# Reordering the hand-over to the second layer: mask products, statistics, an early aggregate and one transfer

### What does this kernel compute?

```python
# layer 0
n = _gn(x)
FQ = abs(inverse FFT of the few lowest frequencies of floor(255 * (|n| - min) / range))
q = conv1x1(FQ, Wq, bq);  v = conv1x1(n, Wv, bv)
mask = maximum over the rows of q, seen as (B*H, C*W)   # the softmax over a batch of one is 1
mask = mask repeated for every row, reshaped to x
x = x + (v + v * mask)
# layer 1
x = x + conv3x3(_gn(x), weight_matrix, padding=1)
```

### What does the change do?

In the last triple VectorE carries out all three mask products ahead of the statistics of the second chunk of the triple before. ScalarE writes the mean and the scaled variance of the early tuple; VectorE keeps its count, takes the last three statistics behind it and waits for ScalarE's two entries only before the closing aggregate. The transfer that adds x to the third chunk of the next to last triple, the last such transfer, is issued by GpSimd ahead of the weight work of that step.

```diff
--- before.py
+++ after.py
@@ -242,6 +242,8 @@
         sums_x = fb("sums_x", [P, 3, len(ACT_LOADS)])
         mv = fb("mv", [P, HALVES, 2])
         gn_t = fb("gn_t", [P, 8, HALVES])
+        early = stats[:, :, RCH - MEMBERS - 1, 3:6]
+        early_n = float((RCH - MEMBERS) * RC)
         first_bias = fb("first_bias", [P, HALVES])
         pre = fb("pre", [P, 2, TR, HALVES * W])
         ext = fb("ext", [P, 2, LOADS])
@@ -303,6 +305,7 @@
         s_wscaled, s_wexact, s_whi, s_wlo = (sem(n) for n in (
             "weight_scaled", "weight_exact", "weight_hi", "weight_lo"))
         s_zero, s_halo, s_xc = sem("zeros_ready"), sem("halo_ready"), sem("chunk_rows_ready")
+        s_agg, s_early = sem("first_chunks_aggregated"), sem("first_chunks_tuple")
         s_pre, s_pre_scaled = sem("first_rows_summed"), sem("first_rows_scaled")
         s_bias6, s_first_hi, s_first_v, s_first_lo = (sem(n) for n in (
             "first_bias", "first_hi_half", "first_v_half", "first_lo_half"))
@@ -449,9 +452,12 @@
                     if tables:
                         pool.wait_ge(s_field, 3 * i + j + 1)
                         table(i + 1, j)
+                    final = i == TRIPLES - 1 and j == MEMBERS - 1
+                    if before and final:
+                        residual(i - 1, j)
                     if units:
                         weights((MEMBERS * i + j) // WSTEPS, (MEMBERS * i + j) % WSTEPS)
-                    if before:
+                    if before and not final:
                         residual(i - 1, j)
                     if i == TRIPLES - 1 and j < 2:
                         first_rows(j, (2, 0)[j])
@@ -620,6 +626,9 @@
                 spread(TRIPLES - 1, j, last_rep[j], last=True)
             act.wait_ge(s_pre, 2)
             act.activation(pre[:, 1], pre[:, 1], ACT.Copy, scale=-4.0).then_inc(s_pre_scaled, 1)
+            act.wait_ge(s_agg, 1)
+            act.activation(early[:, :, 1], mv[:, :, 0], ACT.Copy).then_inc(s_early, 1)
+            act.activation(early[:, :, 2], mv[:, :, 1], ACT.Copy, scale=early_n).then_inc(s_early, 1)
             std(3, 0, 2)
             act.wait_ge(s_zero, 3)
             act.wait_ge(s_pre, 3)
@@ -1054,21 +1063,21 @@
             with dve.Fori(2, TRIPLES - 1) as i:
                 triple(i)
             triple(TRIPLES - 1, last=True)
-            x1_stats(TRIPLES - 2, 1)
             for j in range(MEMBERS):
                 gain(TRIPLES - 1, j, last_mask_ps[j])
+            x1_stats(TRIPLES - 2, 1)
             x1_stats(TRIPLES - 2, 2)
 
             dve.wait_ge(s_stat2, 2 * (RCH - MEMBERS))
             for a in range(HALVES):
                 ins = dve.bn_aggr(mv[:, a, :], stats[:, a, 0:RCH - MEMBERS].rearrange("p c s -> p (c s)"))
-            step(ins)
-            early = stats[:, :, RCH - MEMBERS - 1, 3:6]
-            mark(dve.memset(early[:, :, 0], float((RCH - MEMBERS) * RC)))
-            mark(dve.tensor_copy(early[:, :, 1], mv[:, :, 0]))
-            step(dve.tensor_scalar(early[:, :, 2], mv[:, :, 1], float((RCH - MEMBERS) * RC), None, ALU.mult))
+            ins.then_inc(s_agg, 1)
+            dve.wait_ge(s_agg, 1)
+            mark(dve.memset(early[:, :, 0], early_n))
             for j in range(MEMBERS):
                 x1_stats(TRIPLES - 1, j, last=True)
+            dve.wait_ge(s_early, 2)
+            dve.wait_ge(dve_step, steps[0])
             dve.wait_ge(s_stat2, 2 * RCH)
             group_norm(1, 2, 0, 2, 2 * MEMBERS + 1, 2 * (RCH - MEMBERS) - 1)
```

### What does the profiler show before the change?

How to read it: one execution, slowest core, us unless ns; L and a number is a source line. 1 busy time by engine, 2 the same in 40 slices (tenths; PEclk the granted TensorE clock), 3 DMA queues, 4 the chain that set the end, 5 groups by cost and what they waited for, 6 DMA issues and landing times.

```text
span 490.9 us, 6824 instructions
## 1 busy us (share of the span) xinstructions
PE 428.7 (87%) x2198; PEld 363.5 (74%) x2198; DVE 377.8 (77%) x626; ACT 219.9 (45%) x320; POOL 115.2 (23%) x148
## 2 busy tenths in 40 slices
PE   0066999998999999996169999999999999999994
PEld 0022444665677777774069999999999999999994
DVE  5689997656368999997879994894895886786760
ACT  1358537764688888886035213312411511421200
POOL 1164000000539988999600000000000000000000
PEclk9997899999999999999569999999999999999999
DMA  8953000114318888888200011002003003003003
GB/s 337 414 220 73 0 0 2 32 32 115 86 27 168 163 164 152 152 162 183 37 0 2 0 77 53 1 9 120 0 0 128 0 0 129 0 0 128 0 0 128
DMA packets 14438, 40.41 MB, mean 82 GB/s; under 512 B 1364, under 2 KB 8151, under 8 KB 14295
## 3 DMA queue, kind: packets, MB, share of 16 engines
q0 software_dynamic: 8400, 15.34, 16.6%
q1 hardware_dynamic: 6022, 24.89, 13.1%
HBM read 30.79 MB, written 9.44 MB: 82 GB/s over the span
## 4 chain that ended last, share of the span: by engine, by line
PE 64%; DVE 11%; ACT 10%; issue 5%; DMA 5%; POOL 2%; SPq 1%; DVEq 1%; ACTq 0%; POOLq 0%
PE psum L849 46%; PE psum L723 11%; DVE scratch L997 3%; DMA xn<-x 3%; ACT scratch L567 2%; ACT psum L558 2%; ACT scratch L561 2%; PE psum L822 2%; PE psum L705 2%; DVE stats L1031 2%; PE psum L716 2%; DMA value<-x 1%; DMA table_ring<-inverse 1%; DVE value L1023 1%; ACT u_w L570 1%
## 5 line engine op out<-in xcount | busy, mean ns | idle before, releaser
L849 PE MATMUL psum<-v_ring,u_w 128*128 128x384 f32 x1260 | 226.5, 342 | 0.0
L849 PEld LDWEIGHTS psum<-v_ring,u_w 128*128 128x128 f32 x1260 | 226.3, 188 | 0.0
L657 ACT ACTIVATE v_ring<-v_buf 128x768 fp32r<-128x768 f32 x35 | 29.6, 847 | 102.1 <-PE psum L849 94.4
L777 PE MATMUL psum<-wq_sb,scratch 128*128 128x256 f32 x288 | 72.8, 383 | 1.3 <-ACT scratch L567 1.3
L777 PEld LDWEIGHTS psum<-wq_sb,scratch 128*128 128x128 f32 x288 | 49.5, 190 | 13.7 <-DVE class_max L1006 1.4
L723 PE MATMUL psum<-xn,scratch 128*128 128x512 f32 (+1 forms) x120 | 56.9, 622 | 2.3 <-ACT value L529 2.3
L1109 DVE TENSOR_TENSOR v_ring<-v_buf,v_ring 128x768 fp32r<-128x768 f32 x35 | 33.4, 954 | 21.2 <-ACT v_ring L657 21.2
L723 PEld LDWEIGHTS psum<-xn,scratch 128*128 128x128 f32 x120 | 22.9, 199 | 27.2 <-issue 27.0
L923 DVE TENSOR_REDUCE ext<-xn (+1 forms) x24 | 40.1, 1744 | 0.9 <-POOL xn L385 0.6
L388 POOL DMA_DIRECT2D table_ring<-inverse x24 | 20.3, 847 | 85.6 <-PE psum L766 85.2
L997 DVE TENSOR_TENSOR scratch<-scratch,psum 128x768 f32<-128x768 f32 x24 | 22.8, 951 | 19.8 <-ACT scratch L561 15.2
(11 more groups left out here) (113 smaller groups left out, 597.7 us busy)
## 6 DMA issues: line engine op xcount, KB each, us to landing
xn<-x SPq DMA_DIRECT2D x12, 768.0 KB, 12.0
out<-value SPq DMA_DIRECT2D x6, 1536.0 KB, 5.2
value<-x POOLq DMA_DIRECT2D x21, 384.0 KB, 5.5
table_ring<-inverse POOLq DMA_DIRECT2D x24, 288.0 KB, 5.4
region_w<-wconv SPq DMA_DIRECT2D x6, 384.0 KB, 3.3
region_w<-forward SPq DMA_DIRECT2D x1, 1728.0 KB, 19.7
scratch<-x SPq DMA_DIRECT2D x3, 384.0 KB, 5.7
scratch<-wvT SPq DMA_DIRECT2D x1, 256.0 KB, 11.4
```

The costliest lines, as they stand in the source:

```text
L657: act.activation(split_part(p, 0), transformed(p), ACT.Copy).then_inc(s_hi, 1)
L777: pe.matmul(query_ps[:, d], fq[:, j, a, d * P:(d + 1) * P], wq_sb[:, a, :], start=a == 0, stop=False)
L849: last = pe.matmul(product(p, m).rearrange("p t w -> p (t w)"), u_w[:, n, p, wl, m * P:(m + 1) * P], v_ring[:, p % VS, vl, :, n // 3, n % ...
```

### How fast was the old version?

| | before |
|---|---|
| time, median of 3 runs (lowest, highest) | 494.33 us (490.83, 494.84) |
| the profiled execution: its time, its span | 492.71 us, 490.9 us |
| TensorE matmul, busy | 428.7 us (87%) |
| VectorE, busy | 377.8 us (77%) |
| ScalarE, busy | 219.9 us (45%) |
| GpSimd, busy | 115.2 us (23%) |
| last query product ends (L779) | 228.21 us |
| closing aggregate of the second group norm starts (L875) | 244.36 us |
| first convolution products start (L822) | 249.91 us |

### Faster or slower?

Faster: a run takes 0.7% less time than it did.

| | before | changed |
|---|---|---|
| time, median of 10 runs (lowest, highest) | 493.24 us (490.83, 494.84) | 489.27 us (487.93, 492.08) |
| ratio, 95% interval | | 0.993 (0.9906 to 0.9953) |
| the profiled execution: its time, its span | 492.71 us, 490.9 us | 491.03 us, 489.2 us |
| last query product ends | 228.21 us | 228.94 us |
| closing aggregate starts | 244.36 us | 242.17 us |

The kernel became 0.7% faster; by the interval that is 2.3 to 4.6 us of 493.24. In the two profiled executions the hand-over is 2.92 us shorter. Their spans differ by only 1.7 us, because the changed one reached the hand-over 0.73 us later and its first convolution products took 0.53 us longer. The kernel before has ten runs here, with a median of 493.24 us; the three runs that the forecast started from had 494.33 us.

What follows compares the result with a forecast made beforehand. TensorE waits on a thin chain between the last query product and the convolution; the last statistics would start at 238.6 instead of 241.47, so 494.33 - 2.9 = 491.4 us, range 488.7 to 493.9.

Steps and rivals of the forecast that it cites:

- an earlier end of the early aggregate: VectorE between last query product and convolution: early aggregate would end at 238.4 instead of 239.87.
- Mask products ahead of the statistics: VectorE, last triple: first two products fit into the wait for a transfer until 233.99, third ends near 235.05.
- The last transfer has to keep up: GpSimd, ahead of weight work: starts about 1.3 us earlier, must land by 236.1; otherwise 1.5 us of gain remain.
- The additions on GpSimd: GpSimd, hand-over: additions start near 234.4 after the weight work, end near 239.7, ahead of last statistics pair at 240.5.
- The tuple: Early aggregate to last statistics: 1.60 us of three small writes and waits shrink to about 0.15 us.
- The way to slower: First 36 convolution products: TensorE's clock returns later, 12.9 us instead of 8.28, time 496 us; slower by over 1%: 0.05.

### Why was the prediction right, and which step in it was misread?

**The main cause.** The change made the kernel 0.7% faster (493.24 to 489.27 us, ratio 0.993, interval 0.9906 to 0.9953) because the stretch in which TensorE waits between the last query product and the convolution, the hand-over, became 2.92 us shorter, 18.78 us instead of 21.70 us in the profiled executions. The part without which nothing was gained is that VectorE no longer copies two elements while GpSimd is adding. With the new order and the early transfer kept but the tuple (count, mean and scaled variance of the first 21 chunks) written by VectorE again, the hand-over took 21.87 us and the kernel the time of before (ratio 1.0008, interval 0.998 to 1.0036). Of the 2.92 us the first convolution products gave 0.53 us back, so the profiled pair accounts for 2.4 us. The interval of the times, 2.3 to 4.6 us, holds that; the 1.1 us by which its middle (3.5 us) exceeds it is not explained by any run.

**The size of the forecast: near, from a high start.** The forecast was 494.33 - 2.9 = 491.4 us, and 489.27 us was measured. Of these 2.1 us, 1.1 us are the start: ten runs of the kernel before have a median of 493.24 us. The gain of 2.9 us was forecast as 1.5 us from an earlier end of the early aggregate (the one over the first 21 chunks) and 1.45 us from the tuple. Measured from the last query product, the early aggregate ended 1.46 us earlier, and the gap behind it shrank by 1.56 us (1.60 to 0.04 us); 0.11 us more passed between the last statistics and the closing aggregate.

**Mask products ahead of the statistics: right.** The prediction was that VectorE had held the products back behind statistics that wait for a transfer. It put the end of the early aggregate at 238.4, which is 10.2 us behind the last query product of the profile before (228.21); in the changed kernel it ended at 239.14, 10.20 us behind its own (228.94). With that order alone undone VectorE waited 2.38 us for the transfer again and the hand-over took 20.10 us, 1.32 us more; the kernel then took 491.33 us beside 492.52 us of the kernel before.

**The last transfer has to keep up: right, with a size off.** It was predicted to start 1.3 us earlier and to leave 1.5 us of the gain if it landed late. It started 0.99 us earlier relative to the last query product and was not waited for; with its place alone undone VectorE waited 1.09 us and 1.91 us of the gain remained (a hand-over of 19.79 us). So this move, which removes no wait that the profile of before shows, is needed: the earlier products made the transfer the next thing waited for.

**The additions on GpSimd: right.** GpSimd's three additions of x had waited for the first mask product; they were predicted to start at the end of its weight work instead and to end ahead of the last pair of statistics. They started at 234.37, with no wait noted (the last record of the weight work ends at 235.04, inside the first addition's), and ended at 240.29; the last pair of statistics did not wait for them.

**The tuple: the size held, its reading did not.** The prediction took the 1.60 us between early aggregate and last statistics as the price of three small writes and their waits, which moving two of them to ScalarE reduces to 0.15 us (0.04 us measured). But the writes by themselves are not what costs. The copy, one of the three, took 1.46 us before, 3.08 us with the new order and the tuple on VectorE, and 1.38 us when in that kernel GpSimd was also kept from starting anything behind its additions. In each of the three it ended 0.03 us after the record of a GpSimd addition or sum: at 241.37 after 241.34, at 239.57 after 239.54, at 237.75 after 237.72. The copy and GpSimd's next instruction in the kernel before, from its timeline:

```profile
239.91 1.46 DVE L1068 COPY stats<-mv 128x2 f32<-128x2 f32 x1
...
241.29 1.81 POOL L491 TENSOR_TENSOR pre<-pre 128x768 f32<-128x768 f32 x1
```

Its chain of waits shows most of that time as issue, that is, as time for which the profile names nothing that was waited for:

```profile
238.56 1.31 DVE mv L1064 x2
...
239.99 1.29 issue
...
241.47 2.87 DVE stats L1031 x6
```

The Trainium skill's page "SBUF — State Buffer", section "SBUF: two separate sides", says that VectorE and GpSimd share a pair of ports under an exclusive lock, held for a whole instruction, and counts a float32 copy within SBUF among the operations that need it. This case's traces agree: the copy of 128x2 elements came free only with the end of a GpSimd instruction, whereas the memset beside it took 0.06 us and the statistics their usual 0.5 us each. The same page of the Trainium skill, in the same section, names a VectorE instruction with two SBUF inputs beside a GpSimd instruction that reads SBUF as another such case. The traces agree on one instance: the small product that ended with GpSimd's delayed sum took 0.49 us, where it otherwise took 0.16 us.

**So the parts don't add, and the sum had luck.** ScalarE's tuple alone gave 1.78 us (a hand-over of 19.92 us). With it in place, the order without the early transfer gave 0.13 us more (19.79 us). The early transfer without the order gave nothing (20.10 us; the 0.18 us more is a longer wait for the second chunk's transfer, 2.38 against 2.20 us). Both together gave 1.14 us (18.78 us). Without the tuple both together gave nothing (21.87 us): the aggregate then ended while GpSimd's instructions stood back to back, and the copy ended only with the second of them. By the prediction's terms the order and the transfer would have gained 1.5 us there. Its two terms came out because all three parts were in place; that is luck as far as its reading of the tuple goes.

**The way to slower happened only in small.** The prediction named a later return of TensorE's clock and allowed for 12.9 us for the first 36 convolution products. They took 8.81 us in the changed kernel, 8.28 us before, and 7.99 to 9.15 us in the other five profiles; the other 1,260 took 226.34 us in the chains of both kernels. The granted clock of TensorE was 0.50 from 240 to 250 us in both profiles, half speed, i.e. 1.2 GHz. It had fallen early in the hand-over (1.00 from 228 to 230 us and 0.50 from 234 to 236 us in both), behind a wait of TensorE for ScalarE of 3.06 us and ahead of the longer one for VectorE of 10.7 us (before) and 7.8 us (changed). It was 1.00 from 253.5 us on before and from 252.5 us on in the changed kernel. So the products began 2.19 us earlier but the clock rose only about 1 us earlier, and more of them ran at half speed.

What stays open: why GpSimd's records in the changed kernel are 2.40 us long, where they were 1.81 us, though one starts 1.76 us after the other in both. That the copy waits for GpSimd is shown by holding GpSimd back, which shortened the copy by 1.70 us (one profile of each); by which rule the two engines take turns is not shown. No run has the new order alone or the early transfer alone, and none another form of the copy on VectorE.

### What carries over to other kernels?

Look at the length of tiny VectorE instructions beside GpSimd's records: a copy of two elements that takes over 1 us and ends with a GpSimd instruction is probably waiting for it. The cure here was to let an engine write it that did not wait (0.2 us on ScalarE); reordering around it gained nothing while the copy stayed. When a chain is shortened at one place, move up what the next instruction needs as well, even if the profile shows no wait for it yet; here the earlier transfer was worth nothing without the new order and 1.0 us with it. Price the parts of a change against the kernel with the other parts in place, since the length of a wait depends on when it begins.

### What did the runs show of the hardware that was not expected?

A VectorE copy can wait longer than for the GpSimd instruction in progress: with GpSimd's instructions overlapping in the records (the next began at 236.87, the third addition's record ended at 237.79) it took 3.08 us and ended with the next one, and with GpSimd held back behind the addition it took 1.38 us and ended with the addition. In the kernel before, where the two records overlapped by only 0.05 us (241.29 and 241.34), the copy ended with the first of them. That the length of the overlap decides is not shown.

TensorE's granted clock did not rise earlier by as much as the work that needs it began earlier: it rose from 0.50 to 1.00 about 3.5 us after the first convolution products in the kernel before (249.91) and about 4.7 us after them in the changed one (247.72).
